# Graph attention with residual and normalisation: turning the probabilities in 32x32 blocks and a round trip through memory in place of TensorE's transposes

## The chip, the cores and the metric

The kernel runs on one core of a Trainium2 chip. The metric is the device time of one execution in microseconds, the median over several runs. The engines named below are TensorE (PE in the profile; its weight loads are PEld), VectorE (DVE), ScalarE (ACT), GpSimd (POOL) and SyncE (SP, whose queue issues all DMAs of this kernel).

## The reference

For each of 128 graphs with 128 nodes and 384 features: six-head attention, in which a node attends only to its neighbours, then a projection, the residual, and a normalisation without scale or shift.

```python
q, k, v = heads(x @ Wq + bq), heads(x @ Wk + bk), heads(x @ Wv + bv)     # 6 heads of 64
scores = q @ k.T / sqrt(64) + where(adj, 0.0, -9e15)
ctx = softmax(scores) @ v
y = x + (ctx @ Wf + bf)
out = (y - mean(y)) / sqrt(var(y) + 1e-5)
```

All tensors are float32, adj is boolean.

## The kernel before

Each operand of a product is split into a rounded high part and a low remainder (suffixes `_hi`, `_lo`, type fp32r); a product is three matmuls: hi by hi, lo by hi, hi by lo (`product`, L447). The scores (L465) and the transposes of the probabilities (L476) are plain float32.

The work is a software pipeline over slots. In slot n each engine has a fixed list of steps, written out by hand in its `slot(s)` function, each for another graph: `s.has(d)` means a step of graph n+d, `s.at(d)` is the semaphore value n+d. Slots run from FIRST to LAST; those in the middle are a hardware loop of four slots. Engines run freely and meet only at semaphores, in the order of their own lists:

- PE (`slot`, L536): scores of graph n; six 128x128 transposes of the probabilities of graph n-1 into `pc_ps`; two chunks of the query and key products of a pair of graphs into `a_ps` and `b_ps`; the context of graph n-1 into `pc_ps`; the third chunk into `c_ps`; the values of graph n+1 into `b_ps`; the projection of graph n-1 into `o_ps`.
- ACT (`slot`, L315): `pt_hi` (L319, the high part of the transposed probabilities) out of PSUM; the exponentials of graph n, two heads at a time (L301); the copies of query and key chunks with their bias (L312); `ctx_hi` (L331); `xt_hi` (L341); `v_hi` (L345).
- DVE (`slot`, L378): `resid` (L385); six masked maxima (L372); the 32x32-block transpose `xt_full` (L400) of a load that has already arranged the quarters; `pt_lo` (L405); the statistics (L410, L414); `normed` (L419); `ctx_lo` (L425); the reciprocal `prob_inv` (L430); `xt_lo` (L434); `v_lo` (L440).
- POOL (`slot`, L253): `x_bf` (input plus the output bias, L259); `edge_bias` (L266); `var_eps` and `rstd` (L272, L275); `probs` times `prob_inv` (L281).
- SP (`slot`, L218): four loads `x_quads` (L203), `x_in` (L228), `adj_in` (L233), each for one graph, and the store of `normed` (L237).

The lines that tie the transposes to their readers:

```python
pe.wait_ge(probs_done, s.at(0))                                   # transposed_probs, PE
act.wait_ge(pt_done[part], s.at(0))                               # pt_hi, ACT
dve.wait_ge(pt_hi_done[part], s.at(0))                            # pt_lo, DVE
pe.wait_ge(pt_lo_done[0], s.at(0)); pe.wait_ge(pt_lo_done[1], s.at(0))   # context, PE
```

Of the kernel before, what the change touches and what calls it, by code (L numbers as in the profile page):

```python
# [15 lines left out]
F32 = mybir.dt.float32  # L16
F32R = mybir.dt.float32r
# [10 lines left out]
QF = HID // QUADS  # L28
GROUP = 2
# [4 lines left out]
FIRST, LAST = -5, GRAPHS + 2  # L34
LOOP_FROM, LOOP_TO = RING, GRAPHS - 2 * RING
# [62 lines left out]
def build(nc, x, adj, Wq, bq, Wk, bk, Wv, bv, Wf, bf, out):  # L98
    with ExitStack() as ctx:
# [19 lines left out]
        minus_half = sb("minus_half", [128, 1])  # L119

# [12 lines left out]
        v_hi = sb("v_hi", [TOK, 2, HID], F32R)  # L133
        v_lo = sb("v_lo", [TOK, 2, HID], F32R)
# [4 lines left out]
        prob_inv = sb("prob_inv", [TOK, 2, HEADS])  # L139
        pt_hi = sb("pt_hi", [TOK, HEADS * TOK], F32R)  # L140
# [17 lines left out]
        qk_ps = (a_ps, b_ps, c_ps)  # L158
# [10 lines left out]
        x_loaded = [sem(f"x_loaded{j}") for j in range(RING)]  # L169
        adj_loaded = [sem(f"adj_loaded{j}") for j in range(RING)]  # L170
        x_quads_loaded = [sem(f"x_quads_loaded{j}") for j in range(RING)]
# [3 lines left out]
        pt_done = [sem(f"pt_done{i}") for i in range(2)]  # L175
# [4 lines left out]
        pt_hi_done = [sem(f"pt_hi_done{i}") for i in range(2)]  # L180
# [4 lines left out]
        pt_lo_done = [sem(f"pt_lo_done{i}") for i in range(2)]  # L185
# [14 lines left out]
        def _(sp):  # L200
            def x_quads_load(graph, j):
                for quad in range(QUADS):
                    sp.dma_start(x_quads[quad * QUAD:(quad + 1) * QUAD, j],  # L203
                                 x[graph].rearrange("(i r) (quad f) -> quad r i f", i=QUADS, quad=QUADS)[quad],
                                 ).then_inc(x_quads_loaded[j], 16)

# [11 lines left out]
            def slot(s):  # L218
                if s.has(5):
                    jx = (s.j + 1) % RING  # L220
                    if s.after(-1):
                        long_met(sp, s, x_quads_loaded[jx], 64)
                        sp.wait_ge(xt_done, s.at(2))
                    x_quads_load(s.at(5), jx)
                    if s.after(-1):
                        long_met(sp, s, x_loaded[jx], 16)
                        sp.wait_ge(x_bf_done, s.at(2))
                    sp.dma_start(x_in[:, jx, :], x[s.at(5)]).then_inc(x_loaded[jx], 16)  # L228
                if s.has(4):
                    if s.after(0):  # L230
                        long_met(sp, s, adj_loaded[s.j], 16)
                        sp.wait_ge(edges_done, s.at(1))
                    sp.dma_start(adj_in[:, s.j, :], adj[s.at(4)]).then_inc(adj_loaded[s.j], 16)  # L233
                if s.has(-2):
                    long_met(sp, s, stored[s.half(0)], 16)
                    sp.wait_ge(normed_done, s.at(-1))
                    sp.dma_start(out[s.at(-2)], normed[:, s.half(0), :]).then_inc(stored[s.half(0)], 16)  # L237

            slots(sp, slot, near=range(-2, 9))
# [4 lines left out]
        def _(pool):  # L244
# [5 lines left out]
            pool.wait_ge(consts_made, 1)  # L250
            pool.wait_ge(out_bias_made, 1)

            def slot(s):  # L253
                if s.has(2):
                    jb = (s.j + 2) % RING
                    pool.wait_ge(x_loaded[jb], s.turn(2, RING))
                    if s.after(2):
                        pool.wait_ge(resid_done, s.at(-1))
                    nc.gpsimd.tensor_tensor(x_bf[:, jb, :], x_in[:, jb, :], out_bias[:], ALU.add).then_inc(x_bf_done, 1)  # L259
                if s.has(1):  # L260
                    ja = (s.j + 1) % RING
                    long_met(pool, s, adj_loaded[ja], 16)
                    pool.wait_ge(adj_loaded[ja], s.turn(1, RING))
                    if s.after(1):
                        pool.wait_ge(masked[CH - 1], s.at(0))
                    nc.gpsimd.tensor_scalar(edge_bias[:, s.half(1), :], adj_in[:, ja, :], -1.0, -NEG,  # L266
                                            ALU.add, ALU.mult).then_inc(edges_done, 1)
                if s.has(-2):
                    h = s.half(0)
                    long_met(pool, s, mean_done, 1)  # L270
                    pool.wait_ge(mean_done, s.at(-1))
                    nc.gpsimd.tensor_scalar(var_eps[:, h:h + 1], mean_var[:, h, 1:2], EPS, None,  # L272
                                            ALU.add).then_inc(eps_added, 1)
                    pool.wait_ge(eps_added, s.at(-1))
                    nc.gpsimd.tensor_tensor(rstd[:, h:h + 1], var_eps[:, h:h + 1], minus_half[:],  # L275
                                            ALU.pow).then_inc(rstd_done, 1)
                if s.has(0):
                    pool.wait_ge(inv_done, s.at(1))
                    p = probs[:, s.half(0), :].rearrange("q (h k) -> q h k", h=HEADS)
                    r = prob_inv[:, s.half(0), :].unsqueeze(2).to_broadcast([TOK, HEADS, TOK])  # L280
                    nc.gpsimd.tensor_tensor(p, p, r, ALU.mult).then_inc(probs_done, 1)  # L281

            slots(pool, slot, near=range(-1, 6), turns=((RING, 0, 16), (RING, 1, 16)))

        @block.scalar
        def _(act):
# [10 lines left out]
            def exps(s, p):  # L297
                act.wait_ge(masked[p], s.at(1))
                for h in (2 * p, 2 * p + 1):
                    cols = slice(h * TOK, (h + 1) * TOK)  # L300
                    last = nc.scalar.activation(probs[:, s.half(0), cols], neg_scores[:, cols], ACT.Exp, scale=-1.0,  # L301
# [5 lines left out]
            def qk_biased(s, i):  # L307
                par, (w, c) = s.parity(2), QK_CHUNKS[s.j % 2][i]
                src = qk_ps[i][:, 0:GROUP * TOK]
# [5 lines left out]
            def slot(s):  # L315
                if s.has(-1):
                    for part, cols in enumerate((slice(0, 512), slice(512, 768))):
                        act.wait_ge(pt_done[part], s.at(0))
                        nc.scalar.copy(pt_hi[:, cols], pc_ps[:, cols]).then_inc(pt_hi_done[part], 1)  # L319
                if s.has(0):  # L320
                    exps(s, 0)
                if s.qk():
                    qk_biased(s, 0)
                    qk_biased(s, 1)
                if s.has(0):
                    exps(s, 1)
                if s.has(-1):
                    act.wait_ge(ctx_done, s.at(0))
                    for h in range(2):
                        rows = slice(HEAD * h, HEAD * (h + 1))  # L330
                        last = nc.scalar.copy(ctx_hi[rows], pc3[rows, :, h * TOK:(h + 1) * TOK])  # L331
                    last.then_inc(ctx_hi_done, 1)
                if s.has(0):
                    exps(s, 2)
                if s.qk():
                    qk_biased(s, 2)
# [6 lines left out]
                if s.has(1):  # L343
                    act.wait_ge(v_done, s.at(2))
                    nc.scalar.copy(v_hi[:, s.half(1), :], b_ps[:, 0:HID]).then_inc(v_hi_done, 1)  # L345

            slots(act, slot, near=range(0, 9))

        @block.vector
        def _(dve):  # L350
# [27 lines left out]
            def slot(s):  # L378
                if s.has(0):
                    dve.wait_ge(edges_done, s.at(1))  # L380
                if s.has(-2):
                    h = s.half(0)
                    dve.wait_ge(proj_done, s.at(-1))
                    dve.wait_ge(x_bf_done, s.at(-1))
                    nc.vector.tensor_tensor(resid[:, h, :], o_ps[:, 0:HID], x_bf[:, (s.j - 2) % RING, :],  # L385
                                            ALU.add).then_inc(resid_done, 1)
# [7 lines left out]
                if s.has(4):  # L394
                    long_met(dve, s, ident_made, 1)
                    dve.wait_ge(x_quads_loaded[s.j], s.turn(4, RING, 64))
                    if s.after(-2):
                        dve.wait_ge(xt_hi_done, s.at(3))
                        dve.wait_ge(xt_lo_done, s.at(3))
                    nc.vector.transpose(xt_full[:, s.half(0)].rearrange("p c (i r) -> p i c r", i=QUADS),  # L400
                                        x_quads[:, s.j].rearrange("p i (c k) -> p i c k", c=CH)).then_inc(xt_done, 1)
                if s.has(-1):
                    for part, cols in enumerate((slice(0, 512), slice(512, 768))):
                        dve.wait_ge(pt_hi_done[part], s.at(0))
                        nc.vector.tensor_tensor(pt_lo[:, cols], pc_ps[:, cols], pt_hi[:, cols].bitcast(F32),  # L405
                                                ALU.subtract).then_inc(pt_lo_done[part], 1)
                if s.has(-2):
                    h = s.half(0)
                    dve.wait_ge(resid_done, s.at(-1))
                    nc.vector.bn_stats(stats[:], resid[:, h, :]).then_inc(stats_done, 1)  # L410
                if s.has(-2):
# [164 lines left out]
```

## Time and profile before

| | |
|---|---|
| median of 3 runs | 1258.85 us (1258.71 to 1261.27) |
| the profiled execution: its time, its span | 1259.24 us, 1257.4 us |
| busy time PE, DVE, ACT, POOL | 1205.5, 980.7, 816.2, 458.4 us |
| mean granted clock of TensorE | 0.992 |
| DMA | 80.44 MB, 64 GB/s |

The span runs from the first instruction to the last. A busy share is an average over the span; matmuls overlap their weight loads, so a busy PE is not a PE at its peak. In a timeline each line has start, length, engine, code line, operation, result and operands, count, and in brackets the idle time before it with what ended it; "issue" there is idle time for which the profile names no other engine.

### The profile page before, as it was taken

What the parts mean: (1) busy time and instruction counts of PE and PEld (TensorE: products, weight loads), DVE (VectorE), ACT (ScalarE), POOL (GpSimd) and SP (SyncE); (2) the same over time, 40 slices, a digit from 0 to 9 for tenths busy, and PEclk for the clock granted to TensorE, in tenths of its full rate; (3) what the DMA queues carried; (4) which work ended last, traced back from release to release, by engine and by line L of the source; (5) the groups of instructions that cost most, each with busy time, mean ns of one, the idle gap of its engine ahead of it and who ended that gap; (6) DMA issues with size and microseconds to landing.
All of it is one profiled execution on the core that took longest, in us unless ns stands there. A gap on an engine that the chain in (4) does not pass through costs nothing.

```text
span 1257.4 us, 30876 instructions
## 1 busy us (share of the span) xinstructions
PE 1205.5 (96%) x9222; PEld 1131.5 (90%) x9222; DVE 980.7 (78%) x3083; ACT 816.2 (65%) x2693; POOL 458.4 (36%) x647
## 2 busy tenths in 40 slices
PE   3999999999999999999999999999999999999995
PEld 2899999999999999999999999999999999999994
DVE  3687887887887887788788788788788788788775
ACT  2666666666666666666666666666666666666663
POOL 1233333333333333333333333333333333333331
PEclk8999999999999999999999999999999999999997
DMA  7122222222222222222222222222222222222200
GB/s 172 29 65 59 68 67 58 68 67 58 67 68 58 66 69 58 66 70 58 65 70 58 64 70 59 64 71 58 62 68 63 60 70 63 58 70 65 60 25 26
DMA packets 132131, 80.44 MB, mean 64 GB/s; under 512 B 97680, under 2 KB 132112, under 8 KB 132112
## 3 DMA queue, kind: packets, MB, share of 16 engines
q1 hardware_dynamic: 132112, 80.21, 23.9%
q8 instruction: 9, 0.15, 0.1%
q14 instruction: 10, 0.08, 0.0%
HBM read 54.99 MB, written 25.17 MB: 64 GB/s over the span
## 4 chain that ended last, share of the span: by engine, by line
PE 95%; DVE 2%; issue 1%; ACT 1%; SPq 1%; DMA 0%; POOLq 0%; ACTq 0%; POOL 0%; DVEq 0%
PE b_ps L450 9%; PE b_ps L451 9%; PE b_ps L452 9%; PE sc_ps L465 9%; PE pc_ps L476 8%; PE pc_ps L450 6%; PE o_ps L450 6%; PE o_ps L452 5%; PE o_ps L451 5%; PE a_ps L450 4%; PE c_ps L452 4%; PE a_ps L452 4%; PE a_ps L451 4%; PE c_ps L450 4%; PE c_ps L451 4%; PE pc_ps L451 4%
## 5 line engine op out<-in xcount | busy, mean ns | idle before, releaser
L319 ACT CAST pt_hi<-pc_ps 128x512 fp32r<-128x512 f32 (+1 forms) x256 | 110.2, 483 | 326.6 <-PE pc_ps L476 326.6
L301 ACT ACTIVATE probs<-neg_scores,neg_max 128x128 f32<-128x128 f32 x768 | 302.0, 398 | 4.3 <-DVE neg_max L372 1.1
L281 POOL TENSOR_TENSOR probs<-probs,prob_inv 128x768 f32<-128x768 f32 x128 | 188.3, 1471 | 286.1 <-DVE prob_inv L430 286.1
L434 DVE TENSOR_TENSOR xt_lo<-xt_full,xt_hi 128x384 fp32r<-128x384 f32 x128 | 189.5, 1480 | 68.6 <-ACT xt_hi L341 68.6
L259 POOL TENSOR_TENSOR x_bf<-x_in,out_bias 128x384 f32<-128x384 f32 x128 | 129.9, 1015 | 216.7 <-DVE resid L385 197.5
L372 DVE CUSTOM_DVE_ANT_0 neg_scores<-sc_ps,edge_bias 128x128 f32<-128x128 f32 x768 | 172.0, 286 | 1.3 <-PE sc_ps L465 1.1
L419 DVE TENSOR_SCALAR normed<-resid,mean_var,rstd 128x384 f32<-128x384 f32 x128 | 61.4, 480 | 138.3 <-POOL rstd L275 138.3
L425 DVE TENSOR_TENSOR ctx_lo<-pc_ps,ctx_hi 64x384 fp32r<-64x384 f32 x256 | 142.1, 555 | 19.5 <-ACT ctx_hi L331 5.8
L301 ACT ACTIVATION_READ_ACCUMULATOR probs<-neg_scores,neg_max 128x1 f32 x768 | 147.3, 192 | 0.0
L331 ACT CAST ctx_hi<-pc_ps 64x384 fp32r<-64x384 f32 x256 | 121.4, 474 | 25.8 <-PE pc_ps L452 19.3
L450 PE MATMUL o_ps<-wf_hi,ctx_hi 128*128 128x384 f32 x384 | 130.9, 341 | 5.0 <-DVE ctx_lo L425 5.0
L450 PE MATMUL pc_ps<-pt_hi,v_hi 128*128 128x256 f32 x384 | 117.1, 305 | 19.1 <-DVE pt_lo L405 5.8
L452 PE MATMUL o_ps<-wf_lo,ctx_hi 128*128 128x384 f32 x384 | 130.7, 340 | 0.0
L451 PE MATMUL o_ps<-wf_hi,ctx_lo 128*128 128x384 f32 x384 | 130.5, 340 | 0.0
L450 PE MATMUL b_ps<-wv_hi,xt_hi 128*128 128x384 f32 x384 | 130.0, 338 | 0.0
L451 PE MATMUL b_ps<-wv_hi,xt_lo 128*128 128x384 f32 x384 | 129.7, 338 | 0.0
L452 PE MATMUL b_ps<-wv_lo,xt_hi 128*128 128x384 f32 x384 | 129.5, 337 | 0.0
L272 POOL TENSOR_SCALAR var_eps<-mean_var 128x1 f32<-128x1 f32 x128 | 28.3, 221 | 271.1 <-DVE mean_var L414 271.1
L405 DVE TENSOR_TENSOR pt_lo<-pc_ps,pt_hi 128x512 fp32r<-128x512 f32 (+1 forms) x256 | 126.1, 531 | 0.9 <-ACT pt_hi L319 0.9
L465 PEld LDWEIGHTS sc_ps<-k_full,q_full 64*128 64x128 f32 x1536 | 95.6, 187 | 32.4 <-issue 32.1
L465 PE MATMUL sc_ps<-k_full,q_full 64*128 64x128 f32 x1536 | 120.1, 289 | 0.0
L476 PE MATMUL pc_ps<-ident,probs 128*128 128x128 f32 x768 | 112.7, 283 | 0.4 <-POOL probs L281 0.4
(88 smaller groups left out, 3425.6 us busy)
## 6 DMA issues: line engine op xcount, KB each, us to landing
x_quads<-in_x_dram SPq DMA_DIRECT2D x512, 48.0 KB, 1.8
x_in<-in_x_dram SPq DMA_DIRECT2D x128, 192.0 KB, 2.4
out_dram<-normed SPq DMA_DIRECT2D x128, 192.0 KB, 1.9
adj_in<-in_adj_dram SPq DMA_DIRECT2D x128, 16.0 KB, 2.0
stage_q<-in_L_gnn_Wq_dram SPq DMA_DIRECT2D x4, 144.0 KB, 2.8
stage_k<-in_L_gnn_Wk_dram SPq DMA_DIRECT2D x4, 144.0 KB, 3.5
stage_v<-in_L_gnn_Wv_dram SPq DMA_DIRECT2D x4, 144.0 KB, 4.1
stage_f<-in_L_gnn_Wf_dram SPq DMA_DIRECT2D x1, 576.0 KB, 6.1
```

The source lines that it names most:

```text
L259: nc.gpsimd.tensor_tensor(x_bf[:, jb, :], x_in[:, jb, :], out_bias[:], ALU.add).then_inc(x_bf_done, 1)
L281: nc.gpsimd.tensor_tensor(p, p, r, ALU.mult).then_inc(probs_done, 1)
L301: last = nc.scalar.activation(probs[:, s.half(0), cols], neg_scores[:, cols], ACT.Exp, scale=-1.0, bias=neg_max[:, s.half(0), h:h + 1], ac ...
L372: last = nc.vector.tensor_tensor_reduce(out=neg_scores[:, cols], in0=sc_ps[:, here], in1=edge_bias[:, s.half(0), :], scale=-1.0, scalar=FL ...
L405: nc.vector.tensor_tensor(pt_lo[:, cols], pc_ps[:, cols], pt_hi[:, cols].bitcast(F32), ALU.subtract).then_inc(pt_lo_done[part], 1)
L425: last = nc.vector.tensor_tensor(ctx_lo[rows], pc3[rows, :, h * TOK:(h + 1) * TOK], ctx_hi[rows].bitcast(F32), ALU.subtract)
L434: nc.vector.tensor_tensor(xt_lo[:, s.parity(0), :, cols], xt_full[:, s.half(0)], xt_hi[:, s.parity(0), :, cols].bitcast(F32), ALU.subtract ...
L450: nc.tensor.matmul(out_ps, s_hi, m_hi, start=(i == 0), stop=False)
L451: nc.tensor.matmul(out_ps, s_lo, m_hi, start=False, stop=False)
L452: last = nc.tensor.matmul(out_ps, s_hi, m_lo, start=False, stop=(i == len(pairs) - 1))
L465: last = nc.tensor.matmul(sc_ps[:, half * 512 + p * TOK:half * 512 + (p + 1) * TOK], q_full[rows, par, p, here], k_full[rows, par, p, here ...
L476: last = nc.tensor.transpose(pc_ps[:, cols], probs[:, s.half(1), cols], ident[:])
```

## The change

The six transposes on PE are gone. The exponentials write the probabilities in an order by quarter of the keys (j), head and key; POOL's scaling runs over the same order. DVE turns all 128x768 values in 32x32 blocks into `turned`, at the end of its slot. SP stores the four quarters of partitions to a scratch tensor in memory with four DMAs, waits for their landing, and loads the whole back with one DMA as `pt_full`, in which the quarters have changed places. One slot later ACT makes `pt_hi` and POOL (not DVE) makes `pt_lo` from `pt_full`, both in SBUF; the context, the projection and everything behind them come one slot later than before (n-2 and n-3 instead of n-1 and n-2). `xt_lo` goes from DVE to POOL. The context stands between the first and the second chunk on PE. The banks `a_ps`, `b_ps`, `c_ps`, `o_ps` are used in turn by (j+i) mod 4. Loads of x and adj come for two graphs at a time. ACT's order becomes: `v_hi`, `xt_hi`, all six exponentials, first chunk, `ctx_hi`, `pt_hi`, the other chunks. `var_eps` adds a column of constants instead of an immediate.

```diff
-FIRST, LAST = -5, GRAPHS + 2
+FIRST, LAST = -6, GRAPHS + 3
...
 # SP
+                if s.has(-3):
+                    long_met(sp, s, w_loaded["f"], 16)
+                    sp.wait_ge(normed_done, s.at(-2))
+                    sp.dma_start(out[s.at(-3)], normed[:, s.half(1), :]).then_inc(stored[s.half(1)], 16)
+                if s.has(0):
+                    h = s.half(0)
+                    sp.wait_ge(turned_done, s.at(1))
+                    for quad in range(QUADS):
+                        sp.dma_start(turned_dram[h].rearrange("j k i f -> i k j f")[quad],
+                                     turned[quad * QUAD:(quad + 1) * QUAD, h]).then_inc(turned_out[h], 16)
+                    sp.wait_ge(turned_out[h], s.turn(0, 2, 64))
+                    sp.dma_start(pt_full[:, h].rearrange("p i f -> p (i f)"),
+                                 turned_dram[h].rearrange("j k i f -> (j k) (i f)")).then_inc(pt_back[h], 16)
...
 # POOL, in this order: x_bf, xt_lo, edge_bias, var_eps, rstd, probs, pt_lo
+                if s.has(4):
+                    pool.wait_ge(xt_hi_done, s.at(5))
+                    cols = slice(s.half(0) * TOK, (s.half(0) + 1) * TOK)
+                    nc.gpsimd.tensor_tensor(xt_lo[:, s.parity(0), :, cols], xt_full[:, s.half(0)],
+                                            xt_hi[:, s.parity(0), :, cols].bitcast(F32),
+                                            ALU.subtract).then_inc(xt_lo_done, 1)
...
-                    p = probs[:, s.half(0), :].rearrange("q (h k) -> q h k", h=HEADS)
+                    p = probs[:, s.half(0), :].rearrange("q (j h k) -> q h j k", j=QUADS, h=HEADS)
...
+                if s.has(-1):
+                    pool.wait_ge(pt_hi_done, s.at(0))
+                    nc.gpsimd.tensor_tensor(pt_lo[:].rearrange("p (h i q) -> p h i q", h=HEADS, i=QUADS),
+                                            pt_full[:, s.half(1)].rearrange("p i (h q) -> p h i q", h=HEADS),
+                                            pt_hi[:].rearrange("p (h i q) -> p h i q", h=HEADS, i=QUADS).bitcast(F32),
+                                            ALU.subtract).then_inc(pt_lo_done, 1)
...
 # ACT, after ctx_hi and before the second chunk's copy
+                if s.has(-1):
+                    act.wait_ge(pt_back[s.half(1)], s.turn(-1, 2))
+                    nc.scalar.copy(pt_hi[:].rearrange("p (h i q) -> p h i q", h=HEADS, i=QUADS),
+                                   pt_full[:, s.half(1)].rearrange("p i (h q) -> p h i q", h=HEADS),
+                                   ).then_inc(pt_hi_done, 1)
...
 # DVE, in this order: resid, masked maxima, v_lo, statistics, xt_full, prob_inv, normed, ctx_lo, turned
+                    g = s.half(0)
+                    long_met(dve, s, ident_made, 1)
+                    dve.wait_ge(probs_done, s.at(1))
+                    if s.after(2):
+                        dve.wait_ge(pt_lo_done, s.at(-1))
+                    nc.vector.transpose(turned[:, g].rearrange("p j f -> p (j f)"),
+                                        probs[:, g, :]).then_inc(turned_done, 1)
...
 # PE
             def slot(s):
                 if s.has(0):
                     scores(s)
-                if s.has(-1):
-                    transposed_probs(s)
                 if s.qk():
                     qk_products(s, 0)
-                    qk_products(s, 1)
-                if s.has(-1):
+                if s.has(-2):
                     context(s)
                 if s.qk():
+                    qk_products(s, 1)
                     qk_products(s, 2)
                 if s.has(1):
                     values(s)
-                if s.has(-1):
+                if s.has(-2):
                     projection(s)
```

## Rows read from the trace of the kernel before

**Rows 1.** The page's chain that ended last, by engine

```profile
PE 95%; DVE 2%; issue 1%; ACT 1%; SPq 1%; DMA 0%; POOLq 0%; ACTq 0%; POOL 0%; DVEq 0%
```

**Rows 2.** Busy time in one slot: PE, PEld, DVE, ACT, POOL (instructions); clock, DMA share, GB/s

```profile
600.00:609.44 9.44, 9.34 (x74) 8.79 (x73) 7.62 (x24) 6.31 (x22) 3.55 (x6) 1.00 0.25 64
```

**Rows 3.** The scores' matmuls over the whole run: min/median/max ns, first and last start

```profile
L465 PE MATMUL sc_ps<-k_full,q_full x1536: 272/272/373, 36.9 to 1234.0; 64*128 64x128 f32 x192
```

**Rows 4.** Timeline of one slot, TensorE's weight loads

```profile
601.56 0.75 PEld L465 LDWEIGHTS sc_ps<-k_full,q_full 64*128 64x128 f32 x12 [0.25 <-issue]
...
602.43 0.64 PEld L476 LDWEIGHTS pc_ps<-ident,probs 128*128 128x128 f32 x6
...
603.04 0.19 PEld L450 LDWEIGHTS a_ps<-xt_hi,wq_hi 128*128 128x128 f32 x1
...
604.10 0.19 PEld L450 LDWEIGHTS b_ps<-xt_hi,wk_hi 128*128 128x128 f32 x1
...
605.51 0.19 PEld L450 LDWEIGHTS pc_ps<-pt_hi,v_hi 128*128 128x128 f32 x1 [0.27 <-issue]
...
609.14 0.19 PEld L450 LDWEIGHTS o_ps<-wf_hi,ctx_hi 128*128 128x128 f32 x1
```

**Rows 5.** The same timeline, VectorE

```profile
600.22 1.50 DVE L434 TENSOR_TENSOR xt_lo<-xt_full,xt_hi 128x384 fp32r<-128x384 f32 x1 [0.46 <-ACT xt_hi L341]
...
602.70 0.28 DVE L372 CUSTOM_DVE_ANT_0 neg_scores<-sc_ps,edge_bias 128x128 f32<-128x128 f32 x1
...
603.12 0.08 DVE L372 DVE_READ_ACCUMULATOR2_ANT neg_max<- 128x1 f32 x1
...
604.46 0.98 DVE L405 TENSOR_TENSOR pt_lo<-pc_ps,pt_hi 128x512 fp32r<-128x512 f32 x2
...
606.01 0.18 DVE L414 BATCH_NORM_AGGREGATE mean_var<-stats 128x2 f32<-128x6 f32 x1
...
607.35 0.48 DVE L419 TENSOR_SCALAR normed<-resid,mean_var,rstd 128x384 f32<-128x384 f32 x1 [1.16 <-POOL rstd L275]
...
607.87 1.12 DVE L425 TENSOR_TENSOR ctx_lo<-pc_ps,ctx_hi 64x384 fp32r<-64x384 f32 x2
```

**Rows 6.** The same timeline, ScalarE

```profile
604.27 0.40 ACT L301 ACTIVATE probs<-neg_scores,neg_max 128x128 f32<-128x128 f32 x1
...
604.66 0.47 ACT L312 ACTIVATE q_full<-a_ps,bq_col 128x256 f32<-128x256 f32 x1
...
606.88 0.96 ACT L331 CAST ctx_hi<-pc_ps 64x384 fp32r<-64x384 f32 x2 [0.16 <-PE pc_ps L452]
```

**Rows 7.** Groups of instructions by shape: busy us, mean ns of one

```profile
L400 DVE STREAM_TRANSPOSE xt_full<-x_quads 128x384 f32<-128x384 f32 x128 | 73.5, 574 | 0.0
...
L353 DVE TENSOR_SCALAR stage_q<-stage_q 128x1152 f32<-128x1152 f32 x1 | 0.8, 760 | 5.4 <-DMA stage_q<-in_L_gnn_Wq_dram 5.4
```

**Rows 8.** The same timeline, GpSimd

```profile
599.84 1.47 POOL L281 TENSOR_TENSOR probs<-probs,prob_inv 128x768 f32<-128x768 f32 x1 [2.08 <-DVE prob_inv L430]
...
602.86 1.01 POOL L259 TENSOR_TENSOR x_bf<-x_in,out_bias 128x384 f32<-128x384 f32 x1 [1.55 <-DVE resid L385]
...
606.65 0.57 POOL L275 TENSOR_TENSOR rstd<-var_eps,minus_half 128x1 f32<-128x1 f32 x1
```

**Rows 9.** SyncE's queue in the timeline, and two of the page's DMA issues with landing

```profile
608.63 1.86 SPq L203 DMA_DIRECT2D x_quads<-in_x_dram  x4
...
x_in<-in_x_dram SPq DMA_DIRECT2D x128, 192.0 KB, 2.4
out_dram<-normed SPq DMA_DIRECT2D x128, 192.0 KB, 1.9
```

**Rows 10.** The line of xt_lo over the whole run: min/median/max ns

```profile
L434 DVE TENSOR_TENSOR xt_lo<-xt_full,xt_hi x128: 558/1504/1509, 21.6 to 1205.1; 128x384 fp32r<-128x384 f32 x128
```

**Rows 11.** Timeline of another slot: GpSimd's rstd and VectorE's normed behind it

```profile
625.54 0.57 POOL L275 TENSOR_TENSOR rstd<-var_eps,minus_half 128x1 f32<-128x1 f32 x1
...
626.14 0.48 DVE L419 TENSOR_SCALAR normed<-resid,mean_var,rstd 128x384 f32<-128x384 f32 x1 [1.06 <-POOL rstd L275]
```

More of the change, by code:

```diff
@@ L229, in slot @@
[L229 to L237, printed above, removed]
@@ L239, in _ @@
-            slots(sp, slot, near=range(-2, 9))
+                if s.has(6) and s.j % 2 == 0:
+                    two, par = bass.ds(s.at(6), 2), (s.j + 6) % RING
+                    if s.after(-2):
+                        long_met(sp, s, x_quads_loaded[par // 2], 64)
+                        sp.wait_ge(xt_done, s.at(4))
+                    for quad in range(QUADS):
+                        sp.dma_start(x_quads[quad * QUAD:(quad + 1) * QUAD, par:par + 2].rearrange("r g i f -> r (g i) f"),
+                                     x[two].rearrange("g (i r) (quad f) -> quad r (g i) f", i=QUADS, quad=QUADS)[quad],
+                                     ).then_inc(x_quads_loaded[par // 2], 16)
@@ L240, in _ @@
+            slots(sp, slot, near=range(-3, 9), turns=((2, 0, 64), (2, 1, 64)))
             for j in range(2):
@@ L267, in slot @@
                                             ALU.add, ALU.mult).then_inc(edges_done, 1)
[L268 to L272, printed above, removed]
+                if s.has(-3):
+                    h = s.half(1)
+                    pool.wait_ge(mean_done, s.at(-2))
+                    nc.gpsimd.tensor_tensor(var_eps[:, h:h + 1], mean_var[:, h, 1:2], eps_col[:],
@@ L315, in slot @@
             def slot(s):
-                if s.has(-1):
-                    for part, cols in enumerate((slice(0, 512), slice(512, 768))):
-                        act.wait_ge(pt_done[part], s.at(0))
-                        nc.scalar.copy(pt_hi[:, cols], pc_ps[:, cols]).then_inc(pt_hi_done[part], 1)
                 if s.has(0):
[L321 to L326, printed above, removed]
-                if s.has(-1):
[L328 to L336, printed above, removed]
+                    act.wait_ge(v_done, s.at(1))
+                    nc.scalar.copy(v_hi[:, s.j, :], banks[(s.j + 2) % BANKS][:, 0:HID]).then_inc(v_hi_done, 1)
                 if s.has(4):
@@ L342, in slot @@
                                    xt_full[:, s.half(0)]).then_inc(xt_hi_done, 1)
[L343 to L347, printed above, removed]
+                if s.has(0):
+                    for p in range(CH):
+                        exps(s, p)
+                if s.qk():
+                    qk_biased(s, 0)
+                if s.has(-2):
+                    act.wait_ge(ctx_done, s.at(-1))
+                    for h in range(2):
+                        rows = slice(HEAD * h, HEAD * (h + 1))
+                        last = nc.scalar.copy(ctx_hi[rows], pc3[rows, :, h * TOK:(h + 1) * TOK])
+                    last.then_inc(ctx_hi_done, 1)
+                if s.has(-1):
[3 more added lines that the diff above has]
+                                   ).then_inc(pt_hi_done, 1)
+                if s.qk():
+                    qk_biased(s, 1)
+                    qk_biased(s, 2)
+            slots(act, slot, near=range(-1, 9), turns=((2, -1, 16), (2, 0, 16), (2, 1, 16)))
         @block.vector
@@ L380, in slot @@
                     dve.wait_ge(edges_done, s.at(1))
[L381 to L386, printed above, removed]
+                if s.has(-3):
+                    h = s.half(1)
+                    dve.wait_ge(proj_done, s.at(-2))
+                    dve.wait_ge(x_bf_done, s.at(-2))
+                    nc.vector.tensor_tensor(resid[:, h, :], banks[(s.j + 3) % BANKS][:, 0:HID],
+                                            x_bf[:, (s.j - 3) % RING, :], ALU.add).then_inc(resid_done, 1)
                 if s.has(0):
@@ L402, in slot @@
-                if s.has(-1):
[L403 to L410, printed above, removed]
@@ L419, in slot @@
+                if s.has(0):
+                    dve.wait_ge(exp_done, s.at(1))
+                    nc.vector.reciprocal(prob_inv[:, s.half(0), :], prob_sum[:, s.half(0), :]).then_inc(inv_done, 1)
+                if s.has(-3):
+                    dve.wait_ge(rstd_done, s.at(-2))
+                    if s.after(5):
+                        dve.wait_ge(stored[h], s.turn(-5, 2))
                     nc.vector.tensor_scalar(normed[:, h, :], resid[:, h, :], mean_var[:, h, 0:1], rstd[:, h:h + 1],
@@ L420, in slot @@
                                             ALU.subtract, ALU.mult).then_inc(normed_done, 1)
[L421 to L425 removed]
+                if s.has(-2):
+                    dve.wait_ge(ctx_hi_done, s.at(-1))
+                    for g in range(2):
+                        rows = slice(HEAD * g, HEAD * (g + 1))
+                        last = nc.vector.tensor_tensor(ctx_lo[rows], pc3[rows, :, g * TOK:(g + 1) * TOK],
@@ L468, in scores @@
                 last.then_inc(scores_done, 1)
-            def transposed_probs(s):
-                pe.wait_ge(probs_done, s.at(0))
-                if s.after(2):
-                    pe.wait_ge(ctx_lo_done, s.at(-1))
-                for h in range(HEADS):
-                    cols = slice(h * TOK, (h + 1) * TOK)
-                    last = nc.tensor.transpose(pc_ps[:, cols], probs[:, s.half(1), cols], ident[:])
-                    if h in (3, HEADS - 1):
-                        last.then_inc(pt_done[h // 4], 1)
             def qk_products(s, i):
@@ L507, in context @@
                 last.then_inc(ctx_done, 1)
-            def projection(s):
-                pe.wait_ge(ctx_lo_done, s.at(0))
-                if s.after(2):
-                    pe.wait_ge(resid_done, s.at(-1))
-                product(o_ps[:, 0:HID], [(ctx_hi[:, c, :], ctx_lo[:, c, :], w_hi["f"][:, c, :], w_lo["f"][:, c, :])
-                                         for c in range(CH)]).then_inc(proj_done, 1)
             def values(s):
@@ L549, in slot @@
                     values(s)
-                if s.has(-1):
+                if s.has(-2):
                     projection(s)
-            slots(pe, slot, near=range(-1, 8))
+            slots(pe, slot, near=range(-2, 8))
 _INS = ["x", "adj"] + [f"L0_gnn_{n}" for n in ("Wq", "bq", "Wk", "bk", "Wv", "bv", "Wf", "bf")]
```

179 lines of the change are left out of this document (91 added, 88 removed).

## The prediction, made before the change was run

> **What bounds the kernel now.** I read the chain of waits first. It runs over PE for 95% of the span [rows 1]: the end moves only with what PE does in a slot, or with something that becomes longer than PE's slot. The windows by slot say how far the others are: in 9.44 us PE is busy for 9.34, DVE 7.62, ACT 6.31, POOL 3.55, the DMA engines a quarter of the time [rows 2]. The scores start first at 36.9 and last at 1234.0, 127 slots apart, so a slot takes 9.43 us [rows 3]; 36.9 lie before and 23.4 behind. TensorE's timeline is the view that prices the change. With 0 at the scores' first weight load (601.56): transposes at 0.87, first chunk at 1.48, second at 2.54, context at 3.95, projection at 7.58, next scores at 9.43 [rows 4]. A chunk takes 1.06, so the context could begin at 3.60; it begins 0.07 behind the end of `pt_lo` (604.46 + 0.98 = 605.44), so I read its 0.35 as a wait for `pt_lo`, although the profile names no releaser for the 0.27 that it counts as idle [rows 4, 5]. Other slots repeat the 0.07.
>
> **The change, part by part.**
>
> TensorE. The six transposes leave: 603.04 - 602.43 = 0.61 [rows 4]. The context reads a `pt_lo` made a slot earlier: its 0.35 goes too. Everything else on PE stays in kind and number; a bank taken in turn costs nothing if its reader is done, and the readers (copies, `v_lo`, `resid`) finish 1 to 6 us ahead of the new writer. PE's own slot: 9.43 - 0.61 - 0.35 = 8.47 us. The projection would start at 7.58 - 0.96 = 6.62.
>
> The chain scores, exponentials, context copy, projection. This must fit too, and it is nearly as long. The masked maxima start between 1.0 (scores done) and 1.14 (602.70, today behind other DVE work) and hand over the first pair 0.50 later (603.12 + 0.08); with 0.07 for the semaphore ACT starts at 1.57 to 1.71 [rows 4, 5]. Now all six exponentials come in a row, 0.39 apart: 2.34; then the first chunk's copy 0.47 and `ctx_hi` 0.96 [rows 6], `ctx_lo` 0.03 later for 1.12 [rows 5], another 0.07 to PE: 6.56 to 6.70. Against 6.62 the slot is 8.47 to 8.55; I take 8.50. An exponential that writes in runs of 32 is not in the trace; at the same price it costs nothing, and 0.02 more each is 0.12 a slot, 15 us.
>
> DVE loses `pt_lo` 0.98 and `xt_lo` 1.50 [rows 5] and gains the block transpose of 768 columns. One of 384 takes 0.574 [rows 7]; between that plus 0.41 (what `xt_lo` needs for its 384 columns once it is free, below) and twice it: 0.98 to 1.15. I take 0.98: 7.62 - 2.48 + 0.98 = 6.1 of 8.5, no bound. It starts after `ctx_lo`, at about 6.6, and ends at 7.6.
>
> POOL gains `xt_lo`, like `x_bf` 1.01, and `pt_lo` with 768 columns, between `probs` 1.47 and two `x_bf` 2.02 [rows 8]; I take 1.9, since two full operands are read. 3.55 + 1.01 + 1.9 = 6.5 of 8.5. Its two reordered patterns are not in the trace: below, nothing or a little saved; above, half more on both, 1.7 us, and POOL would need 8.2 and wait for its partners besides.
>
> ACT's `pt_hi` moves from PSUM to SBUF, at most the 0.96 of `ctx_hi` for 768 columns. It stands behind `pt_back`, and behind it stand the copies of the other two chunks: what is late there holds the scores after next.
>
> The round trip. SP's four stores go out 0.465 apart (1.86 for four of like pattern), a store lands 1.9 after its issue [rows 9]: the last at 7.65 + 1.40 + 1.9 = 10.95. Then SP issues the load of 384 KB; 192 KB land in 2.4, and I take 2.4 to 2.9 for twice that: 13.45 to 13.95. `pt_hi` 0.96 and two copies 0.95 bring it to 15.4 to 15.9. The scores of the slot after next start at 17.0: 1.1 us to spare. So the trip itself costs nothing, covered by the slot that was added; without that cover each further us beyond 1.1 costs half a us a slot. On SP, behind its wait for the landing, stand the next slot's loads of x and adj and the store of `normed`. It is free again at 11.4, or 2.9 in the next slot; six issues of loads (some 2.6) and a store end before 7.65, and the loads are needed no earlier than 9.3. The issues per two slots rise from 14 to 18, at 0.35 to 0.47 each: 8 us of 17.
>
> Both ends. The fill is as long as before, since the x loads begin as early. The drain grows: behind the last scores 4.2 to the exponentials' end, 0.3 reciprocal, 1.5 `probs`, 1.0 turning, 6.3 trip, 0.96 + 1.9 for the parts, then context, its copies, projection, statistics and store as now, some 10: 26.4 instead of 23.4.
>
> The sum without contention: 127 x 8.50 + 36.9 + 26.4 = 1143 of span, and 1.8 around it as in the profiled execution (1259.24 against 1257.4; it stands 0.4 above the median, which I neglect): **1145 us**.
>
> **A port of VectorE and GpSimd.** `xt_lo` takes 558 ns at best but 1504 in the median [rows 10]. The timeline shows why: it starts at 600.22 while POOL is in `probs` (599.84 + 1.47 = 601.31) and ends at 601.72, 0.41 behind it [rows 5, 8]. So it stands still until POOL is through. It was off the path; this change moves it to POOL. Left on DVE is `normed`: 0.48 for 384 columns, where 1152 of the same operation take 0.76 [rows 5, 7], 0.36 ns a column against 1.07 for those 0.41. Such speed points to a second port. Today POOL idles while it runs. In the new order `probs` follows `rstd` at once. The inverse is ready about 4.5, 0.3 behind the exponentials. `rstd` ends at about 4.7: maxima from 1.1, six at 0.21 (two in 0.42 from 602.70), two operations over 384 columns at 0.5 to 0.55, a gap of 0.1, so the aggregate starts at 3.5; `rstd` starts 0.64 behind that and takes 0.57 [rows 5, 8]. Who is first? In 99 of 128 slots `normed` starts 0.60 behind `rstd`'s start [rows 11], in the other 29 it is 0.70 [rows 5, 8]; POOL's next instruction would start at about 0.65 (0.57 and the 0.08 that it leaves between two). Three quarters of the slots DVE is first, and POOL waits harmlessly; in one quarter POOL may be. Then `normed` ends at about 6.45, `ctx_lo` at 7.6, and PE's projection starts 1.0 late: 29 us in all. Whether a start in the record is already the taking of the port, no row shows, so 0 to 29, and I take half, 14. **Forecast 1159 us.**
>
> The Trainium skill, page "SBUF — State Buffer", section "Who interferes with whom", says that a `tensor_scalar` in a two-port mode and a GpSimd instruction exclude each other, and that whichever is issued first holds the shared pair to its end. Rows 10 show such a block for a DVE operation with two SBUF operands; for a `tensor_scalar` no run here shows it. By that rule a slot costs 1.0 more wherever POOL is first, by a reading in which only two-operand work is blocked it costs nothing.
>
> **Rivals.**
>
> POOL first in every slot (slower). One mechanism: `normed` behind `probs`, at the projection, 1.0 us a slot; 127 x 9.5 + 65.1 = 1272 us. It decides if POOL starts within 0.60 of `rstd`. For: the margin is 0.05 us. Against: the order in three quarters of the slots.
>
> POOL too slow. With half more on the reordered patterns `rstd` comes about 0.5 late and `ctx_lo` with it: slots of 9.0, 1208 us. For: nothing in the trace has such patterns. Against: 2 us of spare today.
>
> The round trip binds. Stores and a load share the queue with pairs of loads twice as large. If that adds 2.5 to the trip, a slot takes 8.47 + 0.7 = 9.2, 1233 us. For: every landing was measured on a quarter-busy queue [rows 2, 9], and traffic per slot more than doubles. Against: the spare 1.1.
>
> The context's wait does not go, because it was not `pt_lo` that it waited for: 8.85 a slot, 1189 us. Against: that 0.07, the same in other slots.
>
> **How the numbers follow.** Forecast with its own range 1141 to 1180: 0.50. Gap stays or exponentials dearer, 1180 to 1195: 0.10. Round trip: 0.12, some of it beyond 1265. POOL slow: 0.12. POOL first everywhere: 0.16, of it some 0.12 above 1261. A comparison of this kernel tells 0.2% from nothing, as its runs lie 0.2% apart. Slower: 0.12 + 0.04 = 0.16; same 0.04; faster 0.80. The range reaches from 1141, PE's own slot of 8.47 throughout, up to 1265, which leaves out most of the port's rival and some 0.04 of the others.
>
> **What would show it.** Right: slots of 8.5 to 8.6, no gap ahead of the context, `normed` 0.48 in most slots, `pt_hi` hardly waiting for a DMA. Wrong: `normed` at 1.5 or more and the projection waiting for `ctx_lo` (the port); idle ACT ahead of `pt_hi` and scores waiting for a chunk's copy (the trip); DVE waiting for `rstd` while POOL never idles (POOL).

## The result, and the profile after

The changed kernel takes 1227.22 us in the median (1225.54 to 1228.26, 4 runs) against 1258.78 of the kernel before beside it: a ratio of 0.9744, 95% interval 0.9727 to 0.9762. It is faster by 2.6%, a third of the forecast. The time lies in the range; the size of the gain was wrong.

First the length of a slot, from the scores' matmuls over the run (as rows 3: min/median/max ns, first and last start):

```profile
L485 PE MATMUL sc_ps<-k_full,q_full x1536: 272/272/547, 34.6 to 1193.5; 64*128 64x128 f32 x192
```

(1193.5 - 34.6) / 127 = 9.13 us, where [rows 3] gave 9.43 and the forecast 8.50. The fill is 34.6 (36.9 before), the drain 29.6 (26.4 forecast). So the question lies in the slot: 0.30 came, 0.93 was reckoned. TensorE's weight loads in one slot, the answer to [rows 4] (`o_ps` holds the projection here, since the banks go in turn):

```profile
607.53 0.75 PEld L485 LDWEIGHTS sc_ps<-k_full,q_full 64*128 64x128 f32 x12 [0.26 <-issue]
608.40 0.19 PEld L470 LDWEIGHTS o_ps<-xt_hi,wk_hi 128*128 128x128 f32 x1
...
609.47 0.19 PEld L470 LDWEIGHTS pc_ps<-pt_hi,v_hi 128*128 128x128 f32 x1
...
610.52 0.19 PEld L470 LDWEIGHTS a_ps<-xt_hi,wq_hi 128*128 128x128 f32 x1
...
612.66 0.19 PEld L470 LDWEIGHTS c_ps<-wv_hi,xt_hi 128*128 128x128 f32 x1
...
614.88 0.19 PEld L470 LDWEIGHTS o_ps<-wf_hi,ctx_hi 128*128 128x128 f32 x1 [0.67 <-DVE ctx_lo L450]
...
616.64 0.52 PEld L485 LDWEIGHTS sc_ps<-k_full,q_full 64*128 64x128 f32 x8 [0.25 <-issue]
```

Both expected gaps are gone: the first chunk follows the scores at 0.87, and the context follows that chunk after 1.07, with nothing between. But a new one stands in front of the projection, 0.67 in which TensorE waits for `ctx_lo`. Without it the slot would be 9.11 - 0.67 = 8.44; the forecast's "PE's own slot" was 8.47. Why `ctx_lo` is late shows the timeline of GpSimd, VectorE and TensorE a slot earlier, the answer to [rows 5, 8, 11]:

```profile
598.40 0.75 PEld L485 LDWEIGHTS sc_ps<-k_full,q_full 64*128 64x128 f32 x12 [0.25 <-issue]
...
602.45 0.55 POOL L295 TENSOR_TENSOR rstd<-var_eps,minus_half 128x1 f32<-128x1 f32 x1
...
602.97 1.48 POOL L301 TENSOR_TENSOR probs<-probs,prob_inv 128x768 f32<-128x768 f32 x1
603.04 1.62 DVE L444 TENSOR_SCALAR normed<-resid,mean_var,rstd 128x384 f32<-128x384 f32 x1 [0.28 <-POOL rstd L295]
...
604.58 1.11 DVE L450 TENSOR_TENSOR ctx_lo<-pc_ps,ctx_hi 64x384 fp32r<-64x384 f32 x2
...
605.75 0.19 PEld L470 LDWEIGHTS c_ps<-wf_hi,ctx_hi 128*128 128x128 f32 x1 [0.70 <-DVE ctx_lo L450]
```

`normed` starts 0.07 behind `probs` and takes 1.62 instead of 0.48: it ends at 604.66, 0.21 behind the end of `probs` (604.45). `ctx_lo` comes next on VectorE, and the projection 0.06 behind that. This is the first rival of the prediction, the port. It is so in each of the 125 slots in which a `probs` follows `rstd`: `normed` takes 1.52 to 1.62 there. In the last three, which have no `probs`, it takes 0.48, the minimum in its line over the run:

```profile
L444 DVE TENSOR_SCALAR normed<-resid,mean_var,rstd x128: 478/1617/1623, 63.9 to 1220.3; 128x384 f32<-128x384 f32 x128
```

The groups (busy us, mean ns of one) of the operations that the sum priced:

```profile
L328 ACT ACTIVATE probs<-neg_scores,neg_max 128x128 f32<-128x128 f32 x768 | 298.4, 390 | 313.0 <-DVE neg_max L398 313.0
L304 POOL TENSOR_TENSOR pt_lo<-pt_full,pt_hi 128x768 fp32r<-128x768 f32 x128 | 235.3, 1839 | 95.0 <-ACT pt_hi L366 95.0
L444 DVE TENSOR_SCALAR normed<-resid,mean_var,rstd 128x384 f32<-128x384 f32 x128 | 198.6, 1551 | 43.1 <-POOL rstd L295 43.1
...
L279 POOL TENSOR_TENSOR xt_lo<-xt_full,xt_hi 128x384 fp32r<-128x384 f32 x128 | 130.4, 1019 | 25.6 <-ACT xt_hi L351 25.5
L459 DVE STREAM_TRANSPOSE turned<-probs 128x768 f32<-128x768 f32 x128 | 125.3, 979 | 7.2 <-POOL probs L301 3.2
...
L366 ACT CAST pt_hi<-pt_full 128x768 fp32r<-128x768 f32 x128 | 106.9, 835 | 74.3 <-DMA pt_full<-turned_dram 71.6
```

Only `normed` is far from its price: 1551 ns against 0.48 in [rows 5]. The page's DMA issues (count, KB each, us to landing) give the trip:

```profile
turned_dram<-turned SPq DMA_DIRECT2D x512, 96.0 KB, 2.0
pt_full<-turned_dram SPq DMA_DIRECT2D x128, 384.0 KB, 3.0
```

A store lands after 2.0 (1.9 assumed), the load after 3.0 (2.4 to 2.9 assumed), and ScalarE waits for it for 71.6 us in all.

### The profile page after: what moved, and what is told of

Its sections match the earlier page's. It is cut to its first block and busy times, and to the rows that moved or that the text cites. A ratio compares the mean times of both kernels' runs of the same rounds, so it can differ in the third digit from the quotient of the medians.

```text
span 1223.1 us, 28740 instructions
## 1 busy us (share of the span) xinstructions
PE 1130.8 (92%) x8454; PEld 1040.8 (85%) x8454; DVE 935.1 (76%) x2827; ACT 786.1 (64%) x2565; POOL 808.4 (66%) x904
## 5 line engine op out<-in xcount | busy, mean ns | idle before, releaser
L304 POOL TENSOR_TENSOR pt_lo<-pt_full,pt_hi 128x768 fp32r<-128x768 f32 x128 | 235.3, 1839 | 95.0 <-ACT pt_hi L366 95.0
L444 DVE TENSOR_SCALAR normed<-resid,mean_var,rstd 128x384 f32<-128x384 f32 x128 | 198.6, 1551 | 43.1 <-POOL rstd L295 43.1
L366 ACT CAST pt_hi<-pt_full 128x768 fp32r<-128x768 f32 x128 | 106.9, 835 | 74.3 <-DMA pt_full<-turned_dram 71.6
L279 POOL TENSOR_TENSOR xt_lo<-xt_full,xt_hi 128x384 fp32r<-128x384 f32 x128 | 130.4, 1019 | 25.6 <-ACT xt_hi L351 25.5
L459 DVE STREAM_TRANSPOSE turned<-probs 128x768 f32<-128x768 f32 x128 | 125.3, 979 | 7.2 <-POOL probs L301 3.2
L472 PE MATMUL pc_ps<-pt_lo,v_hi 128*128 128x256 f32 x384 | 108.1, 282 | 0.0
L471 PE MATMUL pc_ps<-pt_hi,v_lo 128*128 128x256 f32 x384 | 107.1, 279 | 0.0
L470 PE MATMUL c_ps<-xt_hi,wq_hi 128*128 128x256 f32 x288 | 85.1, 296 | 5.2 <-POOL xt_lo L279 5.2
L470 PE MATMUL o_ps<-xt_hi,wk_hi 128*128 128x256 f32 x288 | 84.6, 294 | 0.0
L470 PE MATMUL a_ps<-xt_hi,wq_hi 128*128 128x256 f32 x288 | 84.3, 293 | 0.0
```

What stands on the lines that cost most here:

```text
L279: nc.gpsimd.tensor_tensor(xt_lo[:, s.parity(0), :, cols], xt_full[:, s.half(0)], xt_hi[:, s.parity(0), :, cols].bitcast(F32), ALU.subtract ...
L304: nc.gpsimd.tensor_tensor(pt_lo[:].rearrange("p (h i q) -> p h i q", h=HEADS, i=QUADS), pt_full[:, s.half(1)].rearrange("p i (h q) -> p h ...
L444: nc.vector.tensor_scalar(normed[:, h, :], resid[:, h, :], mean_var[:, h, 0:1], rstd[:, h:h + 1], ALU.subtract, ALU.mult).then_inc(normed_ ...
L459: nc.vector.transpose(turned[:, g].rearrange("p j f -> p (j f)"), probs[:, g, :]).then_inc(turned_done, 1)
L470: nc.tensor.matmul(out_ps, s_hi, m_hi, start=(i == 0), stop=False)
```

## The experiments

Three theories were set against each other: the port (`normed` stands still behind `probs`, at a port that by the prediction the two engines share), the trip (the way through the scratch tensor bounds the slot, and TensorE's wait fills time that is lost anyway), and GpSimd's list being too long. Further runs price the removed parts and the trip.

**Probs behind normed.** GpSimd waits for `normed` ahead of the scaling.

```diff
                     pool.wait_ge(inv_done, s.at(1))
+                    if s.has(-3):
+                        pool.wait_ge(normed_done, s.at(-2))
```

> GpSimd's scaling of the probabilities waits until VectorE's normed is done, so that normed can't be held up behind it. Port theory (the changed kernel's slot of 9.12 us holds 0.7 us in which TensorE waits for ctx_lo, because normed stands still for the length of probs): normed back from 1.6 to 0.48 us, the projection's wait gone, slots of about 8.5, 1140 to 1165 us. Trip theory (the round trip through the scratch tensor bounds the slot, and the wait for ctx_lo only fills the time that is lost anyway): probs and the turning start up to 0.5 later, so no gain, 1215 to 1260 us. GpSimd theory (GpSimd's list is too long): a wait more on it makes it slower, 1235 to 1290 us.

1154.31 us (1151.77 to 1155.82), 0.9163 of the kernel before, interval 0.9145 to 0.9182. Its group of `normed`:

```profile
L446 DVE TENSOR_SCALAR normed<-resid,mean_var,rstd 128x384 f32<-128x384 f32 x128 | 61.5, 480 | 69.6 <-POOL rstd L295 69.6
```

A wait added on GpSimd, and 73 us less than the changed kernel: the port theory's number. Trip and GpSimd theories fall as explanations of the missing gain.

**Probs in halves.** Two instructions of three heads in place of one of six.

```diff
-                    nc.gpsimd.tensor_tensor(p, p, r, ALU.mult).then_inc(probs_done, 1)
+                    for g in range(2):
+                        three = slice(3 * g, 3 * g + 3)
+                        last = nc.gpsimd.tensor_tensor(p[:, three], p[:, three], r[:, three], ALU.mult)
+                    last.then_inc(probs_done, 1)
```

> The scaling of the probabilities as two instructions of three heads each, nothing else changed. Port theory with a hold per instruction: normed gets in when the first half ends, some 0.7 us earlier than now, and the projection's wait all but goes: 1140 to 1170 us. If the second half takes the port ahead of the waiting normed: 1225 to 1250 us. Trip and GpSimd theories: no gain, 1225 to 1250 us, since GpSimd only gets an instruction more.

1154.22 us, ratio 0.9163 (0.9147 to 0.9178). Line of `normed` over the run (min/median/max ns), and the group of `probs`:

```profile
L447 DVE TENSOR_SCALAR normed<-resid,mean_var,rstd x128: 478/974/981, 64.4 to 1149.5; 128x384 f32<-128x384 f32 x128
```

```profile
L303 POOL TENSOR_TENSOR probs<-probs,prob_inv 128x384 f32<-128x384 f32 x256 | 221.0, 884 | 5.6 <-DVE prob_inv L442 5.6
```

`normed` now stands still for one half: 0.97 in the median, 0.64 less than in the changed kernel, as the instruction ahead of it is 0.64 shorter (0.83 for the first half, where the whole took 1.475). The mean of 0.88 hides that the second half is the longer one. GpSimd's timeline shows both halves early in the run, where no `normed` runs yet, and with the first one (it starts at 64.4):

```profile
37.95 1.61 POOL L303 TENSOR_TENSOR probs<-probs,prob_inv 128x384 f32<-128x384 f32 x2 [1.91 <-DVE prob_inv L442]
...
64.34 1.73 POOL L303 TENSOR_TENSOR probs<-probs,prob_inv 128x384 f32<-128x384 f32 x2
```

With `normed` beside them the two take 0.12 more, and it is the second that takes it (0.94). So VectorE gets in between two instructions of GpSimd that follow each other at once, and now the second of them stands still. GpSimd has more to do than before, and the kernel is 73 us faster.

**Ctx_lo first.** The two steps change places on VectorE, and nothing else (the diff moves the block of `normed` behind that of `ctx_lo`).

> VectorE makes ctx_lo before normed, nothing else changed; GpSimd's probs starts right behind rstd as in the changed kernel. Port theory: by the time ctx_lo is done probs is over, so normed is not blocked, or blocked off TensorE's path: no wait for ctx_lo, 1145 to 1170 us. If what helps in the kernel with the added wait were the later start of probs and not the free normed: no gain, 1220 to 1235 us.

1154.78 us (1145.84 to 1160.22), ratio 0.9179 (0.915 to 0.9208). `probs` starts 0.51 to 0.52 behind `rstd`, as in the changed kernel, so it was not a later start of `probs` that helped. The line of `normed`, from the shortest execution, shows that it is free in most slots (0.48 in 117 of 128):

```profile
L451 DVE TENSOR_SCALAR normed<-resid,mean_var,rstd x128: 478/480/2122, 65.3 to 1141.0; 128x384 f32<-128x384 f32 x128
```

**Normed through one port.** Its form that also writes an accumulator:

```diff
-                                            ALU.subtract, ALU.mult).then_inc(normed_done, 1)
+                                            ALU.subtract, ALU.mult, accum_out=unused[:, h:h + 1]).then_inc(normed_done, 1)
```

In this form the output lacks the scaling by `rstd`, so the kernel serves for its time alone; sizes, order and engines are as in the changed kernel.

> normed as the form of tensor_scalar that also writes out its accumulator (into an unused column), otherwise the changed kernel; order and starts on GpSimd and VectorE unchanged. If the block comes from normed using a second port (its 0.36 ns a column), and this form uses one: it takes 0.55 to 0.7 us beside a running probs, no wait for ctx_lo, 1145 to 1170 us. If any VectorE read of these operands beside probs is held up, or this form takes two ports as well: normed stays at 1.6 us, 1222 to 1245 us.

1143.52 us (1141.81 to 1144.89), ratio 0.9076 (0.906 to 0.9091). Its timeline:

```profile
605.32 0.55 POOL L296 TENSOR_TENSOR rstd<-var_eps,minus_half 128x1 f32<-128x1 f32 x1
605.83 1.47 POOL L302 TENSOR_TENSOR probs<-probs,prob_inv 128x768 f32<-128x768 f32 x1
...
605.90 0.67 DVE L445 TENSOR_SCALAR_CACHE_REDUCE normed<-resid,mean_var,rstd 128x384 f32<-128x384 f32 x1 [0.26 <-POOL rstd L296]
...
606.60 1.12 DVE L451 TENSOR_TENSOR ctx_lo<-pc_ps,ctx_hi 64x384 fp32r<-64x384 f32 x2
```

`probs` is first by the same 0.07, runs the same 1.47, and `normed` beside it takes 0.67. It takes 0.67 in the last three slots too, where no `probs` runs: by itself it is slower than the 0.48, and next to `probs` it is not held up. So it is the way in which `normed` reads and writes, not its operands or its place, that meets GpSimd.

**Normed on ScalarE**, between `ctx_hi` and `pt_hi`, with the whole computation kept:

```diff
+                    act.wait_ge(shift_done, s.at(-2))
...
+                    nc.scalar.activation(normed[:, h, :], resid[:, h, :], ACT.Identity, scale=rstd[:, h:h + 1],
+                                         bias=shift[:, h:h + 1]).then_inc(normed_done, 1)
```

GpSimd makes `shift`, minus mean times `rstd`, with two one-column operations, and VectorE waits for `normed` of two graphs earlier before it writes `resid` again.

> normed goes to ScalarE, between ctx_hi and pt_hi, as scale rstd and bias minus mean times rstd, the latter made by two more one-column operations on GpSimd; VectorE has no operation left that takes GpSimd's port. Port theory: as the kernel in which probs waits for normed, with probs some 0.1 us earlier and VectorE 0.5 us shorter: 1140 to 1156 us. If ScalarE becomes the bound by its 0.5 us more: 1165 to 1200 us.

1142.41 us (1141.78 to 1143.62), ratio 0.9069 (0.9054 to 0.9085): 9.3% less than the kernel before and 85 us less than the changed one. It is the fastest version found. Its slots, from the scores' line, take (1110.6 - 33.6) / 127 = 8.48.

```profile
L499 PE MATMUL sc_ps<-k_full,q_full x1536: 271/272/516, 33.6 to 1110.6; 64*128 64x128 f32 x192
```

**The transposes back on TensorE**, once in the changed kernel and once on top of the first edit. Six transposes of the identity write `pc_ps` ahead of the context's products, which overwrite them:

```diff
+                for h in range(HEADS):
+                    nc.tensor.transpose(pc_ps[:, h * TOK:(h + 1) * TOK], ident[:], ident[:])
                 for p in range(CH):
                     two = slice(p * 128, (p + 1) * 128)
```

> Six 128x128 float32 transposes of the identity are put back on TensorE, ahead of the context's products (the results are overwritten by the context). Port theory: 0.6 us more of TensorE's work is swallowed by its 0.7 us wait for ctx_lo, 1222 to 1240 us, so that the removal itself has brought nothing so far. If TensorE's own work were the bound of the slot: 127 x 0.61 = 77 us more, about 1304 us.

> Both edits: the scaling waits for normed, and the six transposes of the identity are back on TensorE. Port theory: with the wait gone TensorE is the bound again and the transposes show at full price, 60 to 80 us above the kernel with the first edit alone, 1205 to 1240 us. Trip theory: TensorE has slack, so less than 20 us above that kernel.

In the changed kernel they cost nothing: 1227.29 us (1226.83 to 1231.78), ratio 0.9755 (0.9732 to 0.9777), against 1227.22 without them. With `probs` behind `normed` they cost 1222.73 (1221.57 to 1223.83) - 1154.31 = 68 us. The scores' lines of those two kernels, without the transposes and with them:

```profile
L487 PE MATMUL sc_ps<-k_full,q_full x1536: 272/272/579, 34.3 to 1121.8; 64*128 64x128 f32 x192
...
L487 PE MATMUL sc_ps<-k_full,q_full x1536: 272/272/419, 34.3 to 1189.1; 64*128 64x128 f32 x192
```

Their slots are 8.56 and 9.09. So the change as made took some 70 us of work from TensorE (77 by the prediction's 0.61 a slot), and none of it reached the time.

**Pt_lo first, in the kernel before.** VectorE's `pt_lo` stands ahead of `xt_full` (the two blocks change places). It asks whether the context's gap in [rows 4] was a wait for `pt_lo`.

> The kernel before, with VectorE's pt_lo moved ahead of its transpose xt_full, so that pt_lo ends about 0.5 us earlier in the slot. If the context's 0.35 us is a wait for pt_lo: it goes, 127 x 0.35 = 44 us less, 1210 to 1225 us. If it is no wait for pt_lo: 1255 to 1262 us.

1233.31 us (1232.61 to 1233.62), ratio 0.9787 (0.9771 to 0.9804), so 26 us less. Timeline of TensorE's loads and VectorE:

```profile
610.20 0.19 PEld L450 LDWEIGHTS b_ps<-xt_hi,wk_hi 128*128 128x128 f32 x1
...
610.25 1.02 DVE L397 TENSOR_TENSOR pt_lo<-pc_ps,pt_hi 128x512 fp32r<-128x512 f32 x2
...
611.34 0.19 PEld L450 LDWEIGHTS pc_ps<-pt_hi,v_hi 128*128 128x128 f32 x1
...
613.94 1.12 DVE L425 TENSOR_TENSOR ctx_lo<-pc_ps,ctx_hi 64x384 fp32r<-64x384 f32 x2
...
615.11 0.19 PEld L450 LDWEIGHTS o_ps<-wf_hi,ctx_hi 128*128 128x128 f32 x1
```

The context begins 1.14 behind the chunk where it took 1.41 in [rows 4], and again 0.07 behind the end of `pt_lo` (611.27). It moved with `pt_lo`: it was a wait for it. That not all 44 us came has two reasons. VectorE's list now ends later against the slot: the maxima start 1.33 behind the scores in the mean, where it was 1.14, and `pt_lo` still ends 0.08 too late. And the projection begins 0.05 behind the end of `ctx_lo` (615.06), by 0.04 to 0.08 in all slots but one, where the kernel before left it 0.14 to 0.18 in all but five: it now waits for `ctx_lo`, at the place where the changed kernel waits.

**Xt_lo on GpSimd, in the kernel before**, behind `probs`; one part of the change alone.

> One part of the change alone, on the kernel before: xt_lo on GpSimd, behind probs, instead of VectorE. If the context's 0.35 us in each slot is a wait for pt_lo: VectorE reaches its masked maxima and pt_lo some 0.13 us earlier in the slot, so about 16 us less, 1238 to 1252 us. If that gap is no wait for pt_lo: no change, 1255 to 1262 us.

1258.95 us (1256.5 to 1261.08), ratio 0.9991 (0.9981 to 1.0): no change. It doesn't tell what it was meant to tell about the gap, as its timeline shows:

```profile
608.68 0.75 PEld L465 LDWEIGHTS sc_ps<-k_full,q_full 64*128 64x128 f32 x12 [0.25 <-issue]
...
609.81 0.29 DVE L379 CUSTOM_DVE_ANT_0 neg_scores<-sc_ps,edge_bias 128x128 f32<-128x128 f32 x1 [0.40 <-PE sc_ps L465]
```

The maxima still start 1.13 behind the scores' first load, now with VectorE idle for 0.40 and waiting for the scores. In the kernel before they start at 1.14 with VectorE at work until then [rows 4, 5]: it came free just when the scores were ready. So `pt_lo` came no earlier. What it does show is that taking 1.5 us a slot from VectorE is worth nothing where VectorE's own work was not the bound.

**A longer trip**, on top of the first edit: SyncE loads the 384 KB into a spare tile and waits, before it loads them where they are read.

```diff
+                    sp.dma_start(pt_spare[:, h].rearrange("p i f -> p (i f)"),
+                                 turned_dram[h].rearrange("j k i f -> (j k) (i f)")).then_inc(spare_back[h], 16)
+                    sp.wait_ge(spare_back[h], s.turn(0, 2))
```

> On top of the kernel in which probs waits for normed: between the landing of the four stores and the load back SyncE loads the same 384 KB into a spare tile and waits for it, so the round trip is about 3.1 us longer (its landing is 3.0). If the trip had the 1.1 us to spare of the prediction: (3.1 - 1.1) / 2 x 127 = 127 us more, about 1280 us. If it has nothing to spare in that kernel (its chain holds 8% DMA): 3.1 / 2 x 127 = 197 us more, about 1350 us. If the trip is far from the bound: under 1190 us.

1380.3 us (2 runs), 226 us above the kernel with the first edit and more than either number expected: 1.78 a slot, 3.56 for a trip that takes two slots. The list of waits names the place (engine, for whom, us in total, times, longest):

```profile
ACT pt_hi L373 <- DMA pt_full<-turned_dram: 354.3, 127, 6.3
...
PEld sc_ps L492 <- ACT k_full L347: 156.6, 63, 6.3
```

ScalarE waits for the load, the copies of the chunks stand behind it, and every second slot's scores wait for those. The whole of the addition shows, and more. The spare load lands after 3.0, but the load that is read takes 3.3 in place of 3.2 and the stores 2.4 in place of 2.0; and TensorE, which stands idle for up to 6.3 in front of the scores, has a mean granted clock of 0.922, where it has 0.986 with the first edit alone. What each of these adds was not taken apart, so this run does not say to a few tenths what the trip had to spare. The waits of the kernel with the first edit alone say that it has little:

```profile
PEld sc_ps L487 <- ACT k_full L342: 9.4, 24, 3.4
...
PEld sc_ps L487 <- ACT q_full L342: 4.5, 18, 0.2
```

In 42 slots its scores wait for the copy of a chunk, 13.9 us in all; in the changed kernel, whose slots are longer, in two.

## Why the prediction was right or wrong

**The step that failed: who is first at the port.** The prediction had the block, its place and its victim, and gave it a quarter of the slots at most and 14 us of the sum, by "POOL's next instruction would start at about 0.65 (0.57 and the 0.08 that it leaves between two)". GpSimd starts `probs` 0.51 to 0.53 behind the start of `rstd`, in all of the 125 slots where both stand; VectorE starts `normed` at 0.58 to 0.60 in 72 of 128 slots and at 0.67 to 0.69 in the rest. GpSimd is first every time, by 0.06 to 0.17. The 0.08 is what the kernel before shows in front of `rstd`, which waits for the very instruction ahead of it, and in front of `edge_bias`, which has two waits to pass. `probs` has one wait, for `prob_inv`, which is met 0.2 before, and it starts 0.03 to 0.04 before the record of `rstd` ends. VectorE has a semaphore to wait for, made by that very `rstd`. So the rival with a chance of 0.16 was the truth.

**Its price was too high by half.** 1.0 a slot was reckoned. The kernel with `normed` through one port has slots of (1112.8 - 34.9) / 127 = 8.49, so the block costs 9.13 - 8.49 = 0.64, or 81 us in all, where 14 stood in the sum:

```profile
L486 PE MATMUL sc_ps<-k_full,q_full x1536: 271/272/374, 34.9 to 1112.8; 64*128 64x128 f32 x192
```

With 0 at the scores' first load (598.40): `probs` starts at 4.57 (3.5 + 0.64 + 0.65 = 4.79 reckoned, the same step), `normed` ends at 6.26 (6.45), and `ctx_lo` starts at 6.18, 0.08 before that record ends, where I had 0.03 behind it. The projection starts at 7.35 instead of 7.67. That is why the time fell between the forecast and the rival's 1272, and faster rather than slower.

The page "SBUF — State Buffer" of the Trainium skill, section "Who interferes with whom", agrees with the runs: a `tensor_scalar` of this kind is held to the end of GpSimd's instruction (1.62 against 0.48), the form that writes its accumulator is not (0.67), and the one issued first has the pair.

**The sum without contention** was right: 1145 us, where the two kernels with a free `normed` and an early `probs` take 1142 and 1144. Its two ends are right only together, by luck: 34.9 and 28.5 in the second of these, where 36.9 and 26.4 were reckoned. Its terms: turning 0.979 (0.98), `pt_lo` 1.84 (1.9), `xt_lo` 1.02 (1.01), `pt_hi` 0.835 (at most 0.96), an exponential that writes in runs of 32 at 390 ns the same as before. GpSimd's reordered patterns cost nothing: `probs` takes 1.475 as before. TensorE's own slot came out at 8.44 (8.47). The transposes' 0.61 is 9.09 - 8.49 = 0.60 where TensorE is the bound; the 68 us above are less, since the kernel that they are measured against has slots of 8.56, longer by its waits for the trip.

**The context's gap** was a wait for `pt_lo`, as read from the 0.07; the rival that it stays falls.

**The trip** was not the cause, and "1.1 us to spare" holds for the kernel that the sum describes: with `normed` through one port, the last copy behind the load ends 1.07 ahead of the scores that read it, in the mean. The terms missed in part: the landings are 2.0 and 3.0 in place of 1.9 and 2.4 to 2.9, `pt_hi` is 0.13 shorter, and the prediction's 13.45 to 13.95 holds a tenth more than 10.95 and the landing make, from no row. In the kernel in which `probs` waits, it starts 0.73 later behind `rstd` (1.25 for 0.52); there the spare time is 0.44 in the mean and is used up in the 42 slots. So the trip is the next bound behind the port.

## What to carry to other kernels

When work moves to GpSimd, look at what VectorE does at that moment, above all at its quick operations (0.48 for 384 columns, where `resid` takes 0.56): here a GpSimd instruction that had started first held `normed` until its own end, and what stood behind it on VectorE waited too. Where the VectorE operation is released by a GpSimd instruction, the one that stands behind that on GpSimd can start first, as it did here in all 125 slots, so decide the order with a wait, a shorter instruction, another place or another engine. And before counting the removal of work as a gain, look at the next wait at the end of the same slot: here 0.64 to 0.7 us of new waiting swallowed 0.61 us of removed work.

## What the runs showed that I had not expected

VectorE gets the port between two GpSimd instructions that follow each other without a pause (0.97 for `normed` behind a half of 0.83). A slower form of an operation, 0.67 and 0.08 for the accumulator against 0.48, made the kernel 84 us faster, though it does less. And a wait more on GpSimd, the engine that the change had given more work, made it 73 us faster.
